# Softmax ratio and sums of eight squares moved from DVE to Pool in an audio-tower block

## The edit

Pool now forms the ratio of each group by two products of 128x4 elements, from the reciprocals and sums that DVE still makes. Pool also adds the squares of eight neighbours, in a tree of three additions, with each tile's sum placed in its list ahead of the combine of group 6, 8 or 10, and those of the last three tiles after the last combine and ahead of `normalize`. DVE's ratio instruction and its reductions to `ms` go. The sum of a tile waits for the squares alone, no longer for the copy `on` as well. DVE waits for Pool's combine of group g-2 before it overwrites that group's sums.

```diff
@@ Pool
-                pool.wait_ge(rat_rdy, g + 1)
+                pool.wait_ge(sinv_rdy, g + 1)
+                link(pool.tensor_tensor(ratio[:, g % 3, :], sinv[:, g, NHP:], ssum[:, g % 2, 0:NHP], ALU.mult))
+                link(pool.tensor_tensor(ratio[:, g % 3, :], ratio[:, g % 3, :], neglam[:, :].to_broadcast([P, NHP]),
+                                        ALU.mult))
                 link(pool.tensor_tensor(eg[:, NHP:, :], eg[:, NHP:, :],
                                         ratio[:, g % 3, :].unsqueeze(2).to_broadcast([P, NHP, GP]), ALU.mult))
                 pool.tensor_tensor(ag[:, :, i, :], eg[:, NHP:, :], eg[:, 0:NHP, :], ALU.add).then_inc(a_rdy, 1)
+
+            def sum_squares(T):
+                n_gp = len(gps(T))
+                pool.wait_ge(osq_rdy, T + 1)
+                w = osq[T % 2][:, 0:n_gp].rearrange("p g j (c d) -> p (g j c) d", d=RMSW)
+                link(pool.tensor_tensor(w[:, :, 0:4], w[:, :, 0:4], w[:, :, 4:8], ALU.add))
+                link(pool.tensor_tensor(w[:, :, 0:2], w[:, :, 0:2], w[:, :, 2:4], ALU.add))
+                pool.tensor_tensor(ms[:, 2 * T:2 * T + n_gp].rearrange("p g j c -> p (g j c)"),
+                                   w[:, :, 0], w[:, :, 1], ALU.add).then_inc(ms_rdy, 1)
...
             for g in range(NG):
+                if g >= 6 and g % 2 == 0:
+                    sum_squares((g - 6) // 2)
                 combine(g)
...
+            for T in range(3, NT):
+                sum_squares(T)
             for b in range(2):
                 pool.wait_ge(rms_rdy, b + 1)
@@ ScalarE, output(T)
-                act.activation(osq[T % 2][:, 0:n_gp, :, :], o_, ACT.Square)
+                act.activation(osq[T % 2][:, 0:n_gp, :, :], o_, ACT.Square).then_inc(osq_rdy, 1)
@@ DVE
             def sums(g):
                 dve.wait_ge(e_rdy, g + 1)
+                if g >= 2:
+                    dve.wait_ge(a_rdy, g - 1)
                 link(dve.tensor_reduce(ssum[:, g % 2, :], e[g % 3][:, :, :], AX.X, ALU.add))
-                link(dve.reciprocal(sinv[:, g, :], ssum[:, g % 2, :]))
-                dve.scalar_tensor_tensor(ratio[:, g % 3, :], ssum[:, g % 2, 0:NHP], neglam[:, :],
-                                         sinv[:, g, NHP:], ALU.mult, ALU.mult).then_inc(rat_rdy, 1)
-
-            def sum_squares(T):
-                n_gp = len(gps(T))
-                dve.wait_ge(on_rdy, T + 1)
-                dve.tensor_reduce(ms[:, 2 * T:2 * T + n_gp].rearrange("p g j c -> p (g j c)"),
-                                  osq[T % 2][:, 0:n_gp].rearrange("p g j (c d) -> p (g j c) d", d=RMSW),
-                                  AX.X, ALU.add).then_inc(ms_rdy, 1)
+                dve.reciprocal(sinv[:, g, :], ssum[:, g % 2, :]).then_inc(sinv_rdy, 1)
 
             def mean_squares(b):
                 g0, m = batch_groups(b)[0], len(batch_groups(b))
                 si = sinv[:, g0:g0 + m, 0:NHP]
+                dve.wait_ge(sinv_rdy, g0 + m)
...
                 if 1 <= g < NG - 1:
                     sums(g - 1)
-                if g >= 6 and g % 2 == 0:
-                    sum_squares((g - 6) // 2)
             mean_squares(0)
             sums(NG - 1)
             rms_factors(0)
-            sum_squares(3)
-            sum_squares(4)
-            sum_squares(5)
             mean_squares(1)
```

More of the change, by code:

```diff
@@ L244, in audio_block @@
         kv_ev = sem("kv_ev")
-        s_mm, d_rdy, e_rdy, rat_rdy, a_rdy = sem("s_mm"), sem("d_rdy"), sem("e_rdy"), sem("rat_rdy"), sem("a_rdy")
+        s_mm, d_rdy, e_rdy, sinv_rdy, a_rdy = sem("s_mm"), sem("d_rdy"), sem("e_rdy"), sem("sinv_rdy"), sem("a_rdy")
         at_mm, at_rdy, av_mm, on_rdy = sem("at_mm"), sem("at_rdy"), sem("av_mm"), sem("on_rdy")
+        osq_rdy = sem("osq_rdy")
         ms_rdy, msq_rdy, root_rdy, rms_rdy, on2_rdy = (sem("ms_rdy"), sem("msq_rdy"), sem("root_rdy"), sem("rms_rdy"),
```

## What the kernel has to compute

```python
attn = jax.nn.softmax(scores + causal, axis=-1)
attn = attn[:, :nh] - attn[:, nh:] * lmbda          # 8 heads, two softmaxes each
out = jnp.einsum('bhqk,bhkd->bhqd', attn, v)
o = out.reshape(b, nh, s, nh, dv // nh)             # 64 features in 8 pieces of 8
o = o * jax.lax.rsqrt(jnp.mean(o * o, axis=-1, keepdims=True) + EPS)
o = o.reshape(b, nh, s, dv) * (1.0 - L_INIT)
```

## Where the time went without the edit

| what | value |
|---|---|
| time, median of 3 runs | 170.29 us (168.03 to 170.43) |
| the profiled execution's own time | 169.58 us |
| its span in the trace | 167.8 us |
| PE busy | 145.9 us (87%) |
| DVE busy | 116.9 us (70%) |
| ACT (ScalarE) busy | 81.3 us (48%) |
| POOL busy | 43.7 us (26%) |
| chain that ended last, by engine | PE 39%, DVE 31%, ACT 12% |
| DVE's parts on that chain | e L732 4%, mx L729 4%, ssum L737 3%, ms L745 1% |

### Profiler output for the unedited kernel

The page is one execution under the profiler, slowest core; times in us unless marked ns, Lnnn a source line. Parts: engine busy times, 40 slices in busy tenths (PEclk is TensorE's granted clock), DMA queues, the critical chain, the costliest instruction groups (busy, mean ns, idle before and its releaser), DMA issues.

```text
span 167.8 us, 3387 instructions
## 1 busy us (share of the span) xinstructions
PE 145.9 (87%) x1313; PEld 113.8 (68%) x1319; DVE 116.9 (70%) x262; ACT 81.3 (48%) x191; POOL 43.7 (26%) x66
## 2 busy tenths in 40 slices
PE   1896999993999987999887869999899897899993
PEld 1555999993976876777776648888556585444472
DVE  0189624798847899989998794783999999811121
ACT  3103954333899994554457752245388776100000
POOL 6820200602000067976784546000000000000000
PEclk9999689999599999999999999999999999999999
DMA  5799999851000000000000000000000000011111
GB/s 169 261 363 399 418 407 380 376 187 68 2 0 0 4 0 4 0 4 0 6 0 4 0 2 4 0 0 0 0 0 4 2 0 0 6 63 63 63 63 63
DMA packets 4048, 14.19 MB, mean 85 GB/s; under 512 B 576, under 2 KB 832, under 8 KB 3648
## 3 DMA queue, kind: packets, MB, share of 16 engines
q1 hardware_dynamic: 4032, 13.98, 21.6%
HBM read 12.67 MB, written 1.31 MB: 83 GB/s over the span
## 4 chain that ended last, share of the span: by engine, by line
PE 39%; DVE 31%; ACT 12%; issue 7%; DMA 6%; SPq 3%; DVEq 0%; ACTq 0%
PE bank L906 23%; PE o_ps L906 14%; DMA fc_raw<-w_fc 6%; DVE e L732 4%; DVE mx L729 4%; DVE squ L871 3%; DVE gl L878 3%; DVE ssum L737 3%; ACT qt L492 2%; ACT proj_raw L464 2%; ACT qproj L461 2%; DVE ms L745 1%; DVE v L724 1%; SPq L312 1%; PE bank L1034 1%
## 5 line engine op out<-in xcount | busy, mean ns | idle before, releaser
L906 PE MATMUL bank<-zth,qfc 128*128 128x256 f16 (+2 forms) x84 | 22.0, 293 | 1.2 <-DVE ztl L784 1.1
L906 PE MATMUL bank<-ztl,qfc 128*128 128x256 f16 (+2 forms) x84 | 22.0, 293 | 0.0
L906 PE MATMUL o_ps<-qproj,gh 128*128 128x512 f16 (+1 forms) x60 | 19.6, 344 | 1.7 <-DVE qproj L679 1.7
L906 PE MATMUL bank<-wc,wqkv_s 128*128 128x129 f32 x160 | 20.9, 288 | 0.0
L906 PEld LDWEIGHTS bank<-wc,wqkv_s 128*128 128x128 f32 x160 | 20.2, 204 | 0.6 <-issue 0.5
L906 PE MATMUL o_ps<-qproj,gl 128*128 128x512 f16 (+1 forms) x60 | 19.5, 343 | 0.0
L906 PE MATMUL bank<-ph,mh 128*128 128x360 f32 (+1 forms) x32 | 12.2, 382 | 3.6 <-ACT qt L492 3.3
L899 DVE SCALAR_TENSOR_TENSOR orow<-o_ps,sout,h 128x512 f32<-128x512 f32 (+1 forms) x6 | 4.0, 662 | 15.3 <-PE o_ps L906 15.3
L514 ACT ACTIVATE e<-e,rq 128x512 f32<-128x512 f32 x11 | 7.9, 720 | 13.6 <-DVE e L732 13.4
L376 POOL TENSOR_TENSOR e<-e,ratio 128x256 f32<-128x256 f32 x11 | 6.7, 613 | 25.8 <-DVE ratio L739 25.6
L906 PE MATMUL bank<-kt,qt 64*60 64x60 f32 x352 | 12.0, 218 | 1.3 <-issue 0.8
(11 more groups left out here) (149 smaller groups left out, 342.2 us busy)
## 6 DMA issues: line engine op xcount, KB each, us to landing
wqkv_s<-wqkv SPq DMA_DIRECT2D x10, 512.0 KB, 14.2
fc_raw<-w_fc SPq DMA_DIRECT2D x4, 640.0 KB, 11.5
proj_raw<-w_proj SPq DMA_DIRECT2D x2, 1280.0 KB, 7.2
wo_s<-wo SPq DMA_DIRECT2D x1, 1024.0 KB, 4.9
out<-orow SPq DMA_DIRECT2D x4, 256.0 KB, 2.0
pt<-xT SPq DMA_DIRECT2D x1, 320.0 KB, 3.2
wpos<-w_pos SPq DMA_DIRECT2D x1, 258.0 KB, 2.8
wcol<-w_col SPq DMA_DIRECT2D x1, 256.0 KB, 4.3
```

What stands on the lines that cost most here:

```text
L906: return pe.matmul(o, l, r, start=start, stop=stop, skip_group_check=True)
```

## Expected

DVE bounds the groups until 90 us, then a relay through Pool and PE sets the end. Pool's longer list moves PE's transposes from 99.53 to near 105.4 us, so about 6 us reach the end: 176.5 us, range 172.5 to 180.5.

## Measured

Run time went up by 4.2%.

| | before | changed |
|---|---|---|
| median time of four runs | 169.89 us | 178.06 us |
| ratio to before, 95% interval | | 1.0425 [1.0344, 1.0507] |
| profiled execution, its span | 169.58 us, 167.8 us | 178.63 us, 176.8 us |
| POOL busy | 43.7 us | 56.0 us |
| DVE busy | 116.9 us | 112.0 us |

The account below looks back on a forecast made before the run.

Parts of the forecast that it names:

- the relay: After 90 us: last combine, PE's transposes, ScalarE's squares, mean squares, Pool's normalize and PE again set the end.
- That DVE's saving would not reach the end: Between 73 and 90 us DVE is freed of about 3 us, but Pool pays; slower had chance 0.84.
- The prices on Pool: 1.8 ns an element and 0.15 us fixed: about 0.5 us a group for ratios, 1.5 us a tile for trees.
- The third tree 5 us later than the combine of group 9 used to end, and the last combine 5 us late: Between combines of groups 4 and 9, 2.4 us can be filled; 3 us of ratios and 4.4 us of trees come in.
- DVE's order, mean squares ahead of the last sums: DVE's first-batch mean squares, ahead of the last sums, wait for the third tree; the last combine comes about 5 us late.
- Three more trees ahead of normalize: After the last combine, three trees on Pool push normalize's start from 95.03 us to near 102.
- From normalize to the projection: Normalize's three products take 3.1 us; PE's transposes move from 99.53 to near 105.4 us, so about 6 us reach the end.
- The clock as a rival for the whole loss: Rival in the added-fillers run: clock stays near 1.0, time falls 3 us or more, below 175 us; no chance given.
- Pool's added work slowing DVE, as a rival for the delay of the groups: Part of the rival in the run with only proj moved: 175 us or more; no chance given.
- The way to the other side, small operations so cheap that the waits suffice: Tiny Pool operations and strided sums fit the filled waits, DVE's 3 us come through: 167.5 us; faster had chance 0.03.

## Afterwards

### Why the prediction was right: direction and size held, one piece of the relay was too short

Moments are given in two ways below: as in the lines of the profile, or, where it is said, from the first row maximum that DVE takes in the attention stage, at 54.64 us before and 56.02 us in the changed kernel. How late something is always goes by the second. A tree is the three additions that sum a tile's squares; `proj` is a feed-forward weight of which Pool works two column blocks (5.5 us) between the combines of groups 4 and 7; fillers are matmuls whose results nobody uses and that only keep PE busy.

The main cause: Pool became the chain. It was given 0.56 us for each group's ratio and 1.55 us for the tree of each full tile in a list that had little room, and its list delayed PE twice, ahead of the combines and ahead of normalize. The last combine ended 5.05 us late, and 4.26 us of trees followed it where 1.82 us of waiting had stood, so normalize started 7.49 us late. Three steps show it. With `proj`'s two column blocks moved behind normalize the time went from 1.0425 [1.0344, 1.0507] to 1.0341 [1.0256, 1.0427] of before; these intervals overlap, but in the traces the end came 4.81 us late in place of 7.62. With the last three trees back on DVE as well it went to 1.0054 [1.0003, 1.0105], and with DVE's last sums placed ahead of the mean squares, which wait for the third tree, to 0.9961 [0.9921, 1.0001]. That last kernel still forms the ratio and three trees on Pool, and no loss was measured. Neither move was tried in the kernel before, so it is not shown what they would have gained there without the change.

- **That DVE's saving would not reach the end: right.** DVE got 4.9 us less work (116.9 to 112.0 us) and gave it back as waits for Pool. In the changed kernel's timeline of DVE it waits 2.08 us for a combine ahead of the sums of group 9 (the wait that the change added), and 5.78 us for the third tree:

```profile
87.95 0.69 DVE L756 TENSOR_REDUCE ssum<-e 128x8 f32<-128x512 f32 x1 [2.08 <-POOL a L382]
...
96.03 0.36 DVE L767 TENSOR_TENSOR nx<-ms,sinv 128x192 f32<-128x192 f32 x1 [5.78 <-POOL ms L390]
```

- **The prices on Pool: right.** They were estimated as 1.8 ns an element and 0.15 us fixed, so 0.5 us for a ratio and 1.5 us for a tree. Measured: two products of 0.20 us with 0.07 us of link behind each, and 0.75, 0.40 and 0.30 us for the three additions, 1.55 us with their links. The Trainium skill, page GPSIMD Engine Reference, section 4.1 (Engine selection), puts elementwise work and reductions along the free dimension on VectorE and calls Pool about twice as slow on two inputs. The trace agrees for this work: 1.45 us for the three additions against 0.68 us for DVE's reduction of the same 512 squares. Single two-input operations on 128x512 differ less: 1.09 us for normalize on Pool against 0.69 us for DVE's subtraction of the row maxima, which reads one input from PSUM. Whether the slower engine matters is another question: in the last kernel above, with room in Pool's list, the ratio and three of these trees went with no measured loss.

- **The third tree 5 us later than the combine of group 9 used to end, and the last combine 5 us late: right.** Counted from the first row maximum, the tree ended 5.18 us after that point and the last combine was 5.05 us late. 2.1 of the 2.4 us of waits between the combines of groups 4 and 9 were filled; of the 5.9 us of new work there (five ratios and two trees) 3.8 us were left, and the combine of group 9 came 3.64 us late. With `proj`'s 5.5 us moved away, this combine ended where it had before (34.66 against 34.72 us from the first row maximum).

- **DVE's order, mean squares ahead of the last sums: right as to the wait, small as to the end.** Pool stood idle 1.73 us ahead of its last combine. With the sums put first (in the kernel with `proj` moved and the late trees on DVE) the wait was gone, but in the traces the projection moved by 0.27 us; the medians differ by 1.9 us, and why by more is not shown.

- **Three more trees ahead of normalize: right.** Normalize was forecast near 102 us of the trace and started at 103.90, 1.4 us of which lie ahead of the attention stage. With `proj` moved and the late trees back on DVE, normalize started at 40.29 us from the first row maximum, against 44.65 with `proj` moved and the trees on Pool, and 40.39 before.

- **From normalize to the projection: too short, the term that was mis-sized.** The prediction let the last transposes follow normalize's third product at once and so put 6 us at the end, which makes 176.5 us; measured were 7.3 us at the projection and 178.06 us. In fact the way from the start of normalize to the projection took 5.0 us, nearly the 5.2 us before. The slack that the prediction spent had been a wait of PE, 1.24 us, for DVE's `otl` (a part of the transposed product):

```profile
99.53 0.63 PE L1034 MATMUL bank<-ident,on 128*128 128x128 f32 x4 [1.24 <-DVE otl L775]
```

In the changed kernel this wait was gone, and transposes and fillers at half clock took its place. Four transposes took 1.03 us and four filler passes 0.85 us on the chain, where transposes took 0.63 us before; the granted clock was 0.79 from 106 to 114 us against 1.00. PE had waited twice for Pool:

```profile
94.44 1.12 PE L1016 MATMUL bank<-ident,a 128*128 128x128 f32 x4 [4.08 <-POOL a L382]
...
105.03 0.66 PE L1040 MATMUL bank<-ident,on 128*128 128x128 f32 x4 [2.32 <-POOL on L398]
```

With the first wait the clock fell to 0.50, from 93 to 99 us, and behind the second it stood at 0.50 from 107 to 109 us; it was back at 1.00 from 100 and again from 110 us, with PE at work. The Trainium skill, page TensorE: Matmul & The Clock Gate, section What's actually happening, says that the throttled state is the default and that activity releases it; the trace agrees with these two falls and returns. No run gave this last stretch its clock back, so how much of the mis-sized term the clock made is not shown.

- **The clock as a rival for the whole loss: out.** With 16 more fillers in the 4.1 us that PE waited for Pool the clock was 1.00 from 90 to 98 us, and normalize started at 47.89 us from the first row maximum, against 47.88 without. In the two kernels with `proj` moved and the late trees on DVE the clock stood at 0.50 for some 3 us too, and the projection started at 45.78 and 45.51 us from the first row maximum, against 45.56 before.

- **Pool's added work slowing DVE, as a rival for the delay of the groups: out.** DVE's sums of `e` took 677 ns each from 70 to 130 us, against 676 before, and its subtractions of the row maxima 691 against 692.

- **The way to the other side, small operations so cheap that the waits suffice: no.** A product of 128x4 took 0.20 us, a third of one of 128x256 (0.61 us); nearly all of it is fixed.

One statement made for the runs fell too: that the two halves alone would lose clearly less than the whole, as each would fill the same waits. The trees alone took 1.038 of before [1.0288, 1.0472] and the ratio alone 1.0081 [1.0031, 1.0131]; in the traces, 6.5 and 1.8 us against 7.6 for both. On Pool's own path the statement did hold: the combine of group 9 came 1.52 us late with the trees alone and 0.91 us with the ratio alone, against 3.64 us with both. With the ratio alone, Pool was hardly late (normalize +0.2 us), and the loss came another way: PE's clock fell to 0.50 after a wait of 2.6 us, and the last squares came 8.15 us after the combine of group 9 instead of 6.28. That this is the clock is read from the trace; no run gave this kernel its clock back.

### What to carry to other kernels

Moving work to an idle-looking engine is priced by that engine's list, not by its busy share: add up the waits that stand between the point where the new work is listed and the next result that others need, and compare them with the new work; waits that lie earlier in the list don't count. Work that has to be ready only later (here two column blocks of `proj`) belongs behind the results that others wait for. Where an engine's results come late, look also at what waits behind it: between 84 and 112 us of these traces TensorE had ten waits of 2.0 to 4.1 us, and nine of them were followed by a stretch at half clock; in the kernel before, whose longest wait there was 1.24 us, the clock stayed at 1.00.

### What the runs showed of the hardware that was not expected

A DVE instruction can take several times its usual time while Pool works on normalize. The same scaling of `nx` took 0.26 us for 192 elements, with Pool waiting, and 1.00 us for 160 elements while normalize ran from 103.90 us. The first two lines are from DVE's timeline of the changed kernel; the third is from that of the kernel before, where the same 160 elements took 0.24 us just after Pool had ended its three products of normalize, at 98.17 us:

```profile
96.42 0.26 DVE L769 TENSOR_SCALAR nx<-nx 128x192 f32<-128x192 f32 x1
...
105.19 1.00 DVE L769 TENSOR_SCALAR nx<-nx 128x160 f32<-128x160 f32 x1
```

```profile
98.39 0.24 DVE L758 TENSOR_SCALAR nx<-nx 128x160 f32<-128x160 f32 x1
```

The Trainium skill, page GPSIMD Engine Reference, section 1 (Specifications), says that Pool shares its SBUF interfaces with VectorE, with contention for instructions in a two-port mode or with two inputs from SBUF. These rows fit that; no run here tells the two conditions apart.

A second thing was that filler matmuls meant to hold the clock ran at half clock themselves (24 passes in 5.49 us, where 32 had taken 3.84 us some 12 us earlier, in the kernel with added fillers) and held up the transposes behind them: the projection started at 54.76 us from the first row maximum, against 52.89 without.
